# A six-layer block on one core: silu order in the sparse experts, weight loads and constants moved across a stage boundary, returned rows added inside the next norm

### Which function is being tuned?

```python
x = x + 0.5 * ffn(layernorm(x), w_gate, w1, w3, w2)      # f1; f3 is the same
x = x + mamba(layernorm(x), ...)
x = x + 0.5 * ffn(layernorm(x), w_gate, w1, w3, w2)
x = x + 0.5 * experts32(layernorm(x), ...)                # f4

def ffn(x, w_gate, w1, w3, w2):                           # E=8, top 2, hidden 512
    probs = softmax(30 * tanh(x @ w_gate / 30))
    mask = one_hot(top_k(probs, 2)).sum(-2)
    weights = probs * mask
    for e in range(8):
        h = silu(x @ w1[e]) * (x @ w3[e])
        out = out + h @ w2[e] * weights[:, e:e+1]
```

### Which lines change?

Three things change in the sparse layer. ScalarE takes the silu of block b+1 ahead of the two evictions of block b. Three constant tiles and the weight loads of the first two experts stay in (or move to) the block of the norm, and SyncE issues the loads of the other six experts at the start of the second block. The read-back and the additions leave the sparse layer: a part `Returned` issues the reads in the next layer's norm block, into three sets of buffers instead of two, and `Norm` adds the rows of four tiles just ahead of the statistics of these tiles.

```diff
@@ Norm.vector
             tiles = range(g * self.BATCH, (g + 1) * self.BATCH)
+            if self.returned:
+                self.returned.add(dve, g)
             for t in tiles:
+                if self.returned:
+                    dve.wait_ge(self.returned.s_second, t + 1)
                 nc.vector.bn_stats(out=self.stats[:, t, :], in_=x[:, t * D:(t + 1) * D]).then_inc(self.s_stat, 1)
@@ Sparse
+    EARLY = 2
...
+    def constants(self, pool):
+        nc = self.nc
+        nc.gpsimd.memset(self.resets[:, :, :], 1.0).then_inc(self.s_const, 1)
+        nc.gpsimd.memset(self.first[:, :], 1.0).then_inc(self.s_const, 1)
+        nc.gpsimd.iota(self.code[:, :], pattern=[[1, self.K * NT]], base=0, channel_multiplier=0,
+                       allow_small_or_imprecise_dtypes=True)
+        pool.wait_ge(self.s_const, 2)
+        nc.gpsimd.memset(self.resets[:, :, 0], 0.0)
+        nc.gpsimd.memset(self.first[:, :].rearrange("p (t e) -> p t e", e=self.E)[:, :, 0], 0.0).then_inc(self.s_const, 1)
+
+    def load(self, sp, e):
+        w1, w3, w2 = self.weights
+        sp.dma_start(self.wg[:, e, :, :], w1[e, :, :].rearrange("(k p) f -> p k f", p=P)).then_inc(self.s_w[e], 16)
+        sp.dma_start(self.wu[:, e, :, :], w3[e, :, :].rearrange("(k p) f -> p k f", p=P)).then_inc(self.s_w[e], 16)
+        sp.dma_start(self.wd[:, e, :, :], w2[e, :, :].rearrange("(c p) d -> p c d", p=P)).then_inc(self.s_w[e], 16)
@@ Sparse.run, gpsimd
-            nc.gpsimd.memset(resets[:, :, :], 1.0).then_inc(s_const, 1)
-            nc.gpsimd.memset(first[:, :], 1.0).then_inc(s_const, 1)
-            pool.wait_ge(s_const, 2)
-            nc.gpsimd.memset(resets[:, :, 0], 0.0)
-            nc.gpsimd.memset(by_tile(first)[:, :, 0], 0.0)
-            nc.gpsimd.iota(code[:, :], pattern=[[1, J]], base=0, channel_multiplier=0,
-                           allow_small_or_imprecise_dtypes=True).then_inc(s_const, 1)
@@ Sparse.run, sync
+            for e in range(self.EARLY, E):
+                self.load(sp, e)
             for j in range(RING):
                 sp.wait_ge(s_outd[j], 16 * len(range(j, NBLK, RING)))
-            for q in range(4):
-                if q >= 2:
-                    sp.wait_ge(s_x, q - 1)
-                for j in range(K):
-                    rows = slice(j * T + q * 512, j * T + (q + 1) * 512)
-                    sp.dma_start(back[q % 2][j][:, :, :], self.y_rows[rows, :].rearrange("(t p) d -> p t d", p=P))\
-                        .then_inc(s_back[q], 16)
@@ Sparse.run, scalar
-            for b in range(NBLK):
+            def silu(b):
                 act.wait_ge(s_g, b + 1)
                 if b >= 2:
                     act.wait_ge(s_h, b - 1)
                 nc.scalar.activation(sg[b % 2][:, :], psG[:, :], ACT.Silu).then_inc(s_silu, 1)
+
+            silu(0)
+            for b in range(NBLK):
+                if b + 1 < NBLK:
+                    silu(b + 1)
                 act.wait_ge(s_ht, b + 1)
@@ Sparse.run, vector
-            for q in range(4):
-                dve.wait_ge(s_back[q], 16 * K)
-                for t in range(4):
-                    cols = slice((q * 4 + t) * D, (q * 4 + t + 1) * D)
-                    for j in range(K):
-                        at = q * 4 + t
-                        chain(nc.vector.scalar_tensor_tensor(x[:, cols], back[q % 2][j][:, t, :], wt[:, j, at:at + 1],
-                                                             x[:, cols], ALU.mult, ALU.add))
-                dve.sem_inc(s_x, 1)
@@ new parts (FirstExperts stands in place of RowsOut, which loaded all experts)
+class FirstExperts(Part):
...
+    def sync(self, sp):
+        for e in range(self.sparse.EARLY):
+            self.sparse.load(sp, e)
+
+    def gpsimd(self, pool):
+        self.sparse.constants(pool)
+
+class Returned(Part):
+    RING = 3
...
+    def sync(self, sp):
+        for q in range(4):
+            if q >= self.RING:
+                sp.wait_ge(self.s_second, 4 * (q - self.RING + 1))
+            for j in range(self.K):
+                rows = slice(j * T + q * 512, j * T + (q + 1) * 512)
+                sp.dma_start(self.back[q % self.RING][j][:, :, :], self.y_rows[rows, :].rearrange("(t p) d -> p t d", p=P))\
+                    .then_inc(self.s_back[q], 16)
+
+    def add(self, dve, q):
+        x, share = self.M["x"], self.M["share"]
+        dve.wait_ge(self.s_back[q], 16 * self.K)
+        for j, done in enumerate((self.s_first, self.s_second)):
+            for t in range(4):
+                at = q * 4 + t
+                cols = slice(at * D, (at + 1) * D)
+                if j:
+                    dve.wait_ge(self.s_first, at + 1)
+                self.nc.vector.scalar_tensor_tensor(x[:, cols], self.back[q % self.RING][j][:, t, :], share[:, j, at:at + 1],
+                                                    x[:, cols], ALU.mult, ALU.add).then_inc(done, 1)
@@ ffn1 (mamba likewise, ahead of its norm)
+                returned = [Returned(nc, M, n, norm, y_rows)] if y_rows is not None else []
+                run_block(nc, *returned, norm, Logits(nc, M, n, norm, gate, E, "sigmoid", score[:, :]),
+                          FirstWeights(shared))
```

More of the change, by code:

```diff
@@ L158 @@
     behind = None
+    returned = None
     def __init__(self, nc, M, s, x_loaded=None, ring=4):
@@ L675, in common @@
         "bounds": sb("bounds", [P, NT]),
+        "share": sb("share", [P, 2, NT]),
     }
@@ L734, with __init__ @@
     RING = 4
-    def __init__(self, nc, M, s, E, F):
-        self.nc, self.M, self.E, self.F = nc, M, E, F
+    EARLY = 2
+    def __init__(self, nc, M, s, weights):
+        self.nc, self.M, self.weights = nc, M, weights
+        self.E, self.F = E, F = weights[0].shape[0], weights[0].shape[2]
+        K = self.K
         self.FC = F // P
@@ L745, in __init__ @@
         self.y_rows = nc.dram_tensor(s.name + "_y_rows", (self.K * T, D), F32, kind="Internal").ap()
+        self.resets = s.sb("resets", [P, E, NT])
+        self.first = s.sb("first", [P, NT * E])
+        self.code = s.sb("code", [P, K * NT])
         self.s_w = [s.sem(f"weights{e}") for e in range(E)]
-        self.s_rows = s.sem("xn_rows")
+        self.s_rows, self.s_const = s.sem("xn_rows"), s.sem("const")
+    def constants(self, pool):
[12 more added lines that the diff above has]
+        sp.dma_start(self.wd[:, e, :, :], w2[e, :, :].rearrange("(c p) d -> p c d", p=P)).then_inc(self.s_w[e], 16)
     def run(self, m):
@@ L764, in run @@
         top = m.sb("top", [P, NT * 8])
-        above, equal, first = (m.sb(n, [P, W]) for n in ("above", "equal", "first"))
+        above, equal = (m.sb(n, [P, W]) for n in ("above", "equal"))
+        first, resets, code = self.first, self.resets, self.code
         left = m.sb("left", [P, NT])
         mask16 = m.sb("mask16", [P, E, NT], BF16)
-        resets = m.sb("resets", [P, E, NT])
         incl = m.sb("incl", [P, E, NT])
@@ L778, in run @@
         hot_ab = m.sb("hot_ab", [P, J, 2, NBLK], BF16)
-        code = m.sb("code", [P, J])
         val, fix = m.sb("val", [P, NBLK]), m.sb("fix", [P, NBLK])
@@ L787, in run @@
         share = m.sb("share", [P, E, NT])
-        wt = m.sb("wt", [P, K, NT])
+        wt = M["share"]
         xb = [m.sb(f"xb{j}", [P, D]) for j in range(RING)]
@@ L794, in run @@
         yb = [m.sb(f"yb{j}", [P, D]) for j in range(RING)]
-        back = [[m.sb(f"back{q}{j}", [P, 4, D]) for j in range(K)] for q in range(2)]
         psG, psU = m.ps("G"), m.ps("U")
@@ L798, in run @@
         psR, psTab = psG, psU
-        s_const, s_c, s_max, s_mask, s_rank, s_lo1, s_hi1, s_tab, s_src, s_dst, s_own = (
-            m.sem(n) for n in ("const", "chain", "max", "mask16", "rank", "hot_lo", "hot_hi", "table", "src", "dst", "owner"))
+        s_c, s_max, s_mask, s_rank, s_lo1, s_hi1, s_tab, s_src, s_dst, s_own = (
+            m.sem(n) for n in ("chain", "max", "mask16", "rank", "hot_lo", "hot_hi", "table", "src", "dst", "owner"))
         s_in, s_outd = ([m.sem(f"{n}{j}") for j in range(RING)] for n in ("gathered", "scattered"))
@@ L803, in run @@
             m.sem(n) for n in ("xb_T", "xT", "g", "u", "silu", "h", "h_T", "hT_act", "hT_dve", "o", "y"))
-        s_back = [m.sem(f"back{q}") for q in range(4)]
-        s_x = m.sem("x")
         block = m.block()
@@ L954, in over @@
                 return a[:, :].unsqueeze(2).to_broadcast([P, NT, E])
-            dve.wait_ge(s_const, 3)
+            dve.wait_ge(self.s_const, 3)
             chain(nc.vector.tensor_reduce(sums[:, :], by_tile(prob), AX, ALU.add))
@@ L1069, with __init__ @@
-class RowsOut(Part):
-    def __init__(self, nc, sparse, norm, w1, w3, w2):
-        self.nc, self.sparse, self.norm, self.w = nc, sparse, norm, (w1, w3, w2)
+class FirstExperts(Part):
+    def __init__(self, sparse, norm):
+        self.sparse = sparse
         norm.rows = sparse
     def sync(self, sp):
[L1077 to L1082, removed]
+        for e in range(self.sparse.EARLY):
+            self.sparse.load(sp, e)
```

(38 more changed lines are left out.)

### What did one profiled run look like?

One profiled execution on the slowest core, in us unless ns is written; L12 is line 12 of the kernel. 1 busy time (PEld: TensorE's weight loads), 2 busy tenths in 40 slices (PEclk: granted clock), 3 DMA queues, 4 the chain that ended last, 5 costly groups with the idle time before them and its releaser, 6 DMA issues. The chain is left out here.

```text
span 3386.6 us, 46518 instructions
## 1 busy us (share of the span) xinstructions
PE 2919.2 (86%) x14488; PEld 2042.4 (60%) x14488; DVE 2082.8 (62%) x3606; ACT 1305.7 (39%) x2866; POOL 1493.9 (44%) x1589
## 2 busy tenths in 40 slices
PE   4888369999999999858865999997988886799998
PEld 2444147777777777634443788885444443588887
DVE  4222569888889788732226555555788785555554
ACT  2111224444445444411112222223788886222222
POOL 3222438867777677512222212112677775212120
PEclk7999669888989888779997999998999998899999
DMA  5111200000000000231112111000000000201000
GB/s 208 34 36 33 66 12 13 13 2 13 13 2 13 13 12 1 86 110 34 35 46 61 29 28 28 0 1 15 1 1 0 0 0 8 56 15 28 14 0 25
DMA packets 112898, 93.63 MB, mean 28 GB/s; under 512 B 58467, under 2 KB 99949, under 8 KB 112690
## 3 DMA queue, kind: packets, MB, share of 16 engines
q1 hardware_dynamic: 100978, 68.26, 6.7%
q0 software_dynamic: 7488, 18.63, 1.7%
q10 hardware_dynamic: 4224, 4.19, 0.3%
HBM read 76.37 MB, written 16.52 MB: 27 GB/s over the span
## 5 line engine op out<-in xcount | busy, mean ns | idle before, releaser
L1365 POOL TENSOR_TENSOR atm_probs_lo<-atm_probs,atm_probs_hi 128x512 fp32r<-128x512 f32 x256 | 331.5, 1312 | 113.6 <-ACT atm_probs_hi L1485 112.4
L529 ACT ACTIVATE f_e_h_hi<-f_e_h 128x512 fp32r<-128x512 f32 x192 | 121.5, 633 | 528.4 <-DVE f_e_h L621 528.4
L491 POOL TENSOR_TENSOR f_e_g_hi<-f_e_raw_g,zero 128x768 fp32r<-128x768 f32 x16 | 23.9, 1493 | 629.7 <-PE f6x_O L76 268.6
L1983 POOL TENSOR_TENSOR ssmm_mix<-ssmm_decay,ssmm_cb 128x512 f32<-128x512 f32 x128 | 182.7, 1427 | 230.1 <-DVE ssmm_decay L2238 163.1
L628 DVE TENSOR_TENSOR f_e_h_lo<-f_e_h,f_e_h_hi 128x512 fp32r<-128x512 f32 x192 | 158.9, 827 | 162.4 <-ACT f_e_h_hi L529 162.4
L2215 DVE SCALAR_TENSOR_TENSOR ssmm_conv<-ssmm_padded,ssm_conv_w_x,ssmm_conv 128x512 f32<-128x512 f32 x198 | 217.6, 1099 | 64.3 <-ACT ssmm_conv L2151 61.8
L1531 DVE TENSOR_REDUCE atm_row_max<-atm_S 128x1 f32<-128x512 f32 x256 | 171.0, 674 | 42.1 <-PE atm_S L1406 42.0
L1484 ACT ACTIVATE atm_probs<-atm_T 128x512 f32<-128x512 f32 x256 | 153.1, 598 | 81.9 <-PE atm_T L1425 81.0
L2089 PEld LDWEIGHTS ssmm_ps_y<-ssmm_xdt,ssmm_mix 128*128 128x128 f32 x1024 | 143.4, 216 | 35.7 <-issue 34.4
L2089 PE MATMUL ssmm_ps_y<-ssmm_xdt,ssmm_mix 128*128 128x64 f32 x1024 | 162.8, 310 | 0.0
L2238 DVE TENSOR_TENSOR_SCAN ssmm_decay<-ssmm_ps_decay,ssm_delta 128x512 f32<-128x512 f32 x128 | 155.1, 1212 | 1.8 <-PE ssmm_ps_decay L2047 1.6
(11 more groups left out here) (686 smaller groups left out, 9436.4 us busy)
## 6 DMA issues: line engine op xcount, KB each, us to landing
f_w_g<-in_L_ffn_w_dram SPq DMA_DIRECT2D x16, 512.0 KB, 10.3
f_w_u<-in_L_ffn_w_dram SPq DMA_DIRECT2D x16, 512.0 KB, 10.2
f_w_d<-in_L_ffn_w_dram SPq DMA_DIRECT2D x16, 512.0 KB, 10.9
f_e_raw_g<-in_L_ffn_wg_dram SPq DMA_DIRECT2D x32, 192.0 KB, 2.7
f_e_raw_u<-in_L_ffn_wu_dram SPq DMA_DIRECT2D x32, 192.0 KB, 3.7
f_e_raw_d<-in_L_ffn_wd_dram SPq DMA_DIRECT2D x16, 384.0 KB, 4.5
f1m_back<-f_y_rows SPq DMA_DIRECT2D x8, 512.0 KB, 4.8
f3m_back<-f_y_rows SPq DMA_DIRECT2D x8, 512.0 KB, 4.7
```

The source lines that it names most:

```text
L1365: nc.gpsimd.tensor_tensor(pr[j][1][:, :], pT[j][:, :], pr[j][0][:, :], ALU.subtract)\
L1983: nc.gpsimd.tensor_tensor(mt[j][:, :, :], lt[j][:, :, :], cb[j][:, :].unsqueeze(1).to_broadcast([P, HG, P]), ALU.mult)\
```

### How fast was the old version?

| | |
|---|---|
| median of 3 runs | 3401.93 us (3382.2 to 3402.35) |
| profiled execution, its own time | 3388.36 us |
| its span in the profile | 3386.6 us |
| busy: PE, DVE, ACT, POOL | 2919.2, 2082.8, 1305.7, 1493.9 us |
| mean granted TensorE clock | 0.91 |
| PE waits for f1's and f3's silu before the gate product | 42.8 us in 37 waits, in each |
| loop of f1, first gather to last scatter | 63.6 to about 357 us |
| additions of returned rows | 362.5 to 380.3 us (f1), 1773.1 to about 1791 us (f3) |
| ScalarE in the norm of f4: one tile's norm and one eviction | 0.59 and 0.37 us, 16 tiles |

### What was predicted before the run?

TensorE was taken as the limit in both sparse stages, with one gap per block. Savings of 100 + 15 + 9 = 124 us were to bring 3402 to about 3278 us, range 3248 to 3315.

### Faster or slower?

The edit saved 3.5% of the run time.

| | before | changed |
|---|---|---|
| median | 3396.16 us (3382.2 to 3402.35, 4 runs) | 3271.56 us (3262.41 to 3292.61, 4 runs) |
| span of the profiled execution | 3386.6 us | 3268.5 us |
| mean granted TensorE clock | 0.910 | 0.907 |

The ratio is 0.9647, with a 95% interval of 0.959 to 0.9705: the kernel is 3.5% faster.

A forecast was written before the change was run, and what follows sets the result against it.

The forecast's parts named there:

- The loop: Sparse blocks of f1 and f3: silu first removes the gate product's wait, 1.16 to 1.42 us over 74 waits, taken as 100.
- The boundary before the routing: Before routing in f1 and f3: moving six experts' loads behind it and constants before it saves 8.8 and 6 us.
- the late loads: Six experts' weight loads, issued after the boundary, still have over 20 us of routing to land in.
- The returned rows: After each sparse layer: same 32 additions, 1.76 us boundary after them gone; saves 2 us before mamba, 7 in f4.
- The overlap that it counted on: In f4's norm: ScalarE's 15 us of norm work runs beside the additions; before mamba, GpSimd sets the end.
- The rival: the clock: Gapless sparse loops granted 0.75 (3419 us) or 0.79 (about 3388); chance within 1% 0.05, slower by over 1% 0.02.

### Why was the prediction right, and where it was off?

**The main cause.** The kernel is faster because TensorE no longer waits for a silu once per block of the two sparse layers. ScalarE used to take the silu of the next block only after the output eviction, which itself waits for the down product; the gate product of the block after that needs the buffer which this silu reads, and so waited 1.15 us. With the silu first, the step of a block fell from 7.24 to 5.82 us, and 38 steps in each of two layers went from 272.6 to 218.2 us, 108.8 us together of the 118.1 us by which the profiled span shrank. With this order alone changed, the kernel took 0.9602 of the time before (interval 0.9555 to 0.965); with the rest of the change alone, 0.9958 (0.9925 to 0.999).

**The loop: right, a little undersized.** The prediction priced the gap before the gate product at 1.16 to 1.42 us for 74 waits, 86 to 105 us, and settled on 100. The measured gain was the upper bound, 7.24 - 5.82 = 1.42 us a step, or 105 us for 74 steps. The other 3.9 us of the 108.8 come from the last block of each layer, for which the prediction had no term. There is no gate product left there, but the transposes of the hidden rows waited for the late silu through VectorE's product. Kernel before, end of f1's loop:

```profile
348.99 0.59 ACT L935 ACTIVATE f1m_silu<-f1m_G 128x512 f32<-128x512 f32 x1
349.67 0.69 DVE L1049 TENSOR_TENSOR f1m_h<-f1m_U,f1m_silu 128x512 f32<-128x512 f32 x1 [3.98 <-ACT f1m_silu L935]
...
350.42 0.65 PE L898 MATMUL f1m_H<-ident,f1m_h 128*128 128x128 f32 x4 [1.74 <-DVE f1m_h L1049]
```

From the output eviction of the block before the last one to the last was 5.02 us (348.71 to 353.73) and is 3.06 now (288.43 to 291.49).

**The boundary before the routing: right in size, with one step off.** The prediction said that the block of the norm could not end before SyncE had issued the last weight load, and that with fewer loads and the constants ahead of the boundary the routing would begin 8.8 us earlier in f1 and 6 in f3. It began 9.0 us earlier in f1 (39.92 to 30.88), and in f3 27.2 instead of 33.3 us after the first statistics of the norm. Loads and constants were only moved together; by the rows of f1 the constants are about 0.6 us of it, as the block before began at 39.23 and its routing at 39.92. The prediction also let the late loads land within the routing. In f1 they did not: in the changed kernel the DMA engines still moved 298 GB/s from 54 to 60 us, when the first gathers were out, and none in the 9 us before the first gather of the kernel before. In f1, 1.2 us came back: the first gather landed after at most 5.5 instead of 4.1 us, and TensorE waited 8.3 instead of 5.9 us for it. That the loads caused this was not tested. With this part of the change beside the new silu order, and the additions as before, the first output eviction of f1 came at 72.2 us instead of 80.4 with the silu order alone.

**The returned rows: the step that failed.** The prediction gave 2 us before mamba and 7 in f4 for adding the returned rows inside the next norm. From the last output eviction of f1 to mamba's decay stage the traces show 59.0 and 58.3 us, from that of f3 to the transposes of f4's logits 50.0 and 49.6: 0.7 and 0.4 us. The overlap that it counted on did come. From the first addition to mamba's decay stage it is 42.8 us now (306.97 to 349.8) and was 50.3 (362.49 to 412.8), 7.5 us less where 2 were forecast; to f4's transposes it is 34.4 and was 41.3, 6.9 less where 7 were forecast. The cost that the prediction put at nothing is the later start: from the last output eviction to the first addition it was 8.8 us in f1 and is 15.5, in f3 8.7 and 15.2. The reads now stand behind a program boundary, and GpSimd reaches its first instruction there only 7.99 us (f3: 7.6) after the end of its last scatter's issue. Before, that end of block passed unseen beside the reads and additions: the idle time of GpSimd there was 26.2 us, and all 8 us could hide. With GpSimd's drain taken out of the end of this block, 4.8 and 5.4 us of the two stretches came back (58.3 to 53.5, 49.6 to 44.2 us). With the additions put back at the end of the sparse layer, the stretches lasted 58.8 and 49.9 us and the kernel 0.9642 of the time before, against 0.9647 for the whole change: the move is worth nothing that the totals can measure. Why the overlap before mamba is 7.5 us and not 2 was not tested.

**The rival: the clock.** The prediction feared that a loop without gaps would be granted 0.75 to 0.79 of the full clock, as a window of mamba from 640 to 680 us showed 0.79. The loops ran at 1.00 with TensorE busy 40 of 40 us. The row that it rested on was an average over a change between the two levels. Windows of 2 us of the kernel before, inside that one:

```profile
658.00:660.00 2.00, 2.00 (x15) 1.50 (x13) 1.60 (x5) 1.47 (x3) 1.92 (x5) 1.00 0.00 0
660.00:662.00 2.00, 2.00 (x12) 1.50 (x11) 2.00 (x4) 0.52 (x2) 2.00 (x3) 0.83 0.00 0
662.00:664.00 2.00, 2.00 (x7) 1.07 (x7) 1.93 (x5) 1.39 (x5) 2.00 (x3) 0.50 0.01 4
...
676.00:678.00 2.00, 2.00 (x6) 1.32 (x4) 0.76 (x2) 0.21 (x1) 0.00 (x0) 0.50 0.00 0
678.00:680.00 2.00, 2.00 (x14) 1.50 (x13) 0.00 (x0) 1.43 (x2) 0.00 (x0) 0.91 0.03 8
```

It is 1.00 (2.4 GHz) up to 660 us and 0.50 (1.2 GHz) from 662 to 678, with 7 matmuls from 662 to 664 us where 15 ran from 658 to 660, and TensorE shown busy throughout. This window has no steady 0.79 that a dense loop could fall to. Why mamba's clock fell there was not tested.

**The sum.** 124 us were forecast: 100 for the loops, 15 before the routing, 9 for the returned rows. Up to f4's transposes, mamba left out, 123.5 us came off (808.6 to 685.1): 108.8, 13.6 and 1.1. That this fits so well is partly luck: 9 us too few on the loop, 8 too many on the returned rows. The profiled span shrank by 118.1 us, as everything from f4's transposes on took 6.2 us more for work that is unchanged.

### What carries over to other kernels?

When an in-order engine serves several stages of a software pipeline, put first the operation that frees the busiest engine's next input, and the eviction that waits longest last; the price of the wrong order is read as one idle time in front of one matmul, and where that wait is absent once, as in the first step of a loop, the rows show what the step would be without it, overlap included (here 1.42 us in place of the 1.15 of idle time). Before work is moved across a program boundary, look at which engine reaches the boundary last and what of its end used to hide behind that work. A mean granted clock over a long window is not a level: split the window before it is used as a rival.

### What did the runs show of the hardware?

- At the end of a program block with 39 gathers and 39 scatters by indirect DMA, GpSimd took 7.99 and 7.6 us from the end of its last issue to its next instruction. Without the drain at the end of its part it took 3.11 and 2.7 us, so 4.9 us are the drain's.
- Mamba, unchanged, took 1005.0, 1005.7, 1013.4 and 1020.5 us in four profiled executions, at a mean granted clock of 0.86 to 0.85, and 1016.5 and 1031.2 us in two others, at 0.85 and 0.84, while the sparse loops of one order repeated within 0.1 us. Single executions of one kernel lie 20 to 50 us apart here, so parts worth under 1% are only seen in stretches. What makes mamba's clock vary was not tested.
